# A Trainium2 megakernel: the second layer norm with all channels of a pixel in one partition, the inverse along x with its matrix as weights, and the residual added by matmuls

## The chip, the cores and the metric

One Trainium2 chip, eight cores. Each core computes one image of the batch of eight, with the same program and no traffic between cores. The metric is the device time in microseconds (us) of the slowest core. Engines: TensorE (PE, with PEld for its loads of weights), VectorE (DVE), ScalarE (ACT), GpSimd (POOL), SyncE (SP, which here only issues DMAs). All data are float32, and a matmul of that type stands in the trace as two instructions.

## The reference

Two blocks one after the other on an image of 64 x 64 pixels (y, x) and 16 channels. The first gates the image by an oriented pooling; it ends in x2. The second is this one, and the change lies in its latter half:

```
h  = ln(x2, g1, b1) @ w_te + b_te
F  = fft2(h)
fc = gelu(concat(real(F), imag(F)) @ w_fc + b_fc)
sp = real(ifft2(fc[..., :32] + 1j * fc[..., 32:]))
x1 = x2 + sp @ w_tp + b_tp
h2 = ln(x1, g2, b2) @ w_fe + b_fe          # ln over the 16 channels, eps 1e-3
d  = gelu(depthwise_conv_3x3(h2, w_dw) + b_dw)
out = x1 + d @ w_fp + b_fp
```

## The kernel before

The program is written engine by engine. Each engine runs its own list of instructions in order, and semaphores (`S("name")`) tie them together; that written order is all that sets the order of the work. On TensorE `mm(out, weights, moving, start, stop)` is a matmul, and `keep_clock(n)` issues n matmuls of zeros (128 x 128 by 128) whose result nobody reads: they fill times in which TensorE has nothing to do.

**Up to x2 and the first norm.** The first block fills the first 46 us. x2 lies as (half of the channels, y) on 128 partitions and (x, 8 channels) along the free axis: partitions 0 to 63 hold channels 0 to 7, 64 to 127 the others. POOL then makes x2b = x2 + b_tp (L516). The first norm sums eight channels per partition on VectorE and adds the two halves with a matmul by `half_mean`. Both of its matmuls are in `channel_sums` and `square_sums` (L1017 to L1027); `keep_clock(KEEP_NORM[0][2])` (L1033) covers the rest of it.

**The spectral part** (L1035 to L1096): transform along y into Y, along x into F, transposes FT, mixing G with a Gelu (ScalarE L626), the projection Z by w_tp, inverse along y (P_ps, copied to Pq by both engines), and inverse along x (o_ps). Between Z and the inverse along y stands `keep_clock(KEEP_Z)`, 5 of them (L1081), then the wait for the copies of Z (VectorE L379, and two on ScalarE). The inverse along x uses a channel of Pq as weights and the matrix inv_x as moving operand, 16 matmuls in two groups of 8. The first group (b = 0) can run as soon as the first copies are there; its result lies as x2 does, (half of the channels, y) by (channel, x).

**The second norm.** VectorE adds x2b to each quarter of channels (L842, x1) and sums over the channels of it (L844). TensorE adds the partition halves (`channel_sums(1, 2)`, 2 matmuls). VectorE centres (L805), ScalarE squares (L612), VectorE sums (L810), TensorE adds the halves again (`square_sums(1)`), VectorE adds eps (L813), ScalarE takes the reciprocal root (L615), VectorE refines it in three steps (L816 to L818) and scales into z2 (L820). ScalarE loads the table of the root ahead of it (L608), and that of Gelu behind it (L616). Between the two sums TensorE runs 32 matmuls that transpose x1 into the banks of the result, f_ps and f_late: the residual of the output (L1100 to L1104).

**The convolution.** z2 is transposed window by window. A window is 4 pixels along x with a neighbour on either side, 16 windows, for each half of the channels one matmul of 64 rows and 48 columns of weights (L1108 to L1116). VectorE and ScalarE copy 48 partitions x 512 each into zT (L851, L635). The convolution multiplies zT by cw for the three shifts along y, in three pieces (8, 4 and 4 windows), Gelu in between (L639), then `project` adds w_fp's product to f_ps and f_late, VectorE and ScalarE add b_fp (L854, L856, L641), and two DMAs write the result.

In the trace nearly all matmuls have line L860, the helper `mm`, and all copies of ScalarE L520, so they are told apart by their tiles and shapes. `spec_c` holds the matrices of the transforms, `late_w` and `front_w` weights, `place_c` and `turn_c` masks, `prod` is one tile in which most intermediate values of this part lie (x1, Pq, Z, F, dd, yout), `kept` one with x2b and the norm's values.

Of the kernel before, what the change touches and what calls it, by code (L numbers as in the profile page):

```python
# [133 lines left out]
def edge_rows():  # L134
# [8 lines left out]
    return m.reshape(EDGE_ROWS, -1)  # L143


def laid_out_weights(w):
# [38 lines left out]
    for h in range(2):  # L185
        rows = slice(64 * h, 64 * h + KH)
        half = z(PX + 2, CH, 3, PX, HID)
        for o in range(PX):
            for d in range(3):
                for dy in range(3):  # L190
                    half[o + d, :, dy, o] = f["w_dw"][dy, d]
        dw[rows] = half.reshape(KH, 3, PX, HID)
        fe[rows] = np.tile(f["w_fe"][CH * h:CH * h + CH], (PX + 2, 1))
        g2[rows] = np.tile(f["g2"][CH * h:CH * h + CH], PX + 2)[:, None]
# [964 lines left out]
```

## Time and profile before

| | |
|---|---|
| median of 3 runs | 90.73 us (90.62 to 90.78) |
| the profiled execution | 90.93 us |
| its span on the slowest core (core 2) | 89.1 us |
| spans of the other cores | 87.9 to 89.0 us |
| granted TensorE clock, mean by core | 0.991 to 1.000 |
| PE busy | 81.7 us (92%), 882 instructions |
| DVE busy | 47.5 us (53%) |
| ACT busy | 37.4 us (42%) |
| POOL busy | 29.2 us (33%) |

The span runs from the first to the last instruction of a core; the time of the execution has some more around it. Busy time of TensorE includes the keepers and is modelled at its end, so 92% does not say that TensorE does useful work all the time. The share of an engine is an average over all stages; what sets the time of a stage is read from the chain of waits and the timeline.

### The profile page before, as it was taken

How to read it: one execution, taken by the hardware profiler on the slowest of the kernel's cores; microseconds unless marked ns; L12 is line 12 of the kernel's file. 1: busy time of each engine (PE TensorE's matmuls, PEld its weight loads, DVE VectorE, ACT ScalarE, POOL GpSimd, SP SyncE). 2: the span in 40 equal slices, each digit the busy share in tenths (PEclk: the TensorE clock that was granted, in tenths of full speed). 3: DMA queues.
4: the chain of work that ended last, by engine and by line, in shares of the span. 5: the costliest groups of instructions: out<-in, count | busy, mean ns of one | idle time of the engine just before them, and what ended most of it. 6: DMA issues, size and time to landing. Idle time of an engine off the chain costs nothing.

```text
span 89.1 us, 2118 instructions; the slowest of 8 cores (87.9 to 89.1 us)
## 1 busy us (share of the span) xinstructions
PE 81.7 (92%) x882; PEld 55.4 (62%) x882; DVE 47.5 (53%) x120; ACT 37.4 (42%) x78; POOL 29.2 (33%) x52
## 2 busy tenths in 40 slices
PE   5998999999999999999997899879999999899950
PEld 5964975535545423336766799744999898845410
DVE  0000686999999999950118664640282864530320
ACT  4102238495899005010348362647432735523130
POOL 7400089979982989338302300000000000000000
PEclk9999999999999999999999999999999999999999
DMA  1989700220000000000000000000000000000022
GB/s 29 245 211 277 244 26 6 40 56 0 0 4 7 0 0 7 0 0 7 0 0 0 0 0 7 0 0 0 7 0 0 0 7 0 0 7 0 0 59 59
DMA packets 2286, 2.91 MB, mean 33 GB/s; under 512 B 1168, under 2 KB 1424, under 8 KB 2276
## 3 DMA queue, kind: packets, MB, share of 16 engines
q1 hardware_dynamic: 2132, 2.68, 11.9%
q8 instruction: 7, 0.11, 0.5%
q10 hardware_dynamic: 144, 0.09, 0.4%
q14 instruction: 3, 0.02, 0.1%
HBM read 2.49 MB, written 0.28 MB: 31 GB/s over the span
## 4 chain that ended last, share of the span: by engine, by line
PE 83%; DVE 8%; ACT 3%; issue 2%; ACTq 0%
PE bank L860 82%; DVE st L810 1%; DVE x L791 1%; DVE st L794 1%; PE bank L1055 1%; DVE kept L820 1%; ACT prod L604 1%; ACT prod L520 1%; ACT st L615 1%; ACT hid L528 1%; DVE st L816 1%; DVE st L817 1%; DVE st L818 1%; DVE st L813 1%; ACT prod L641 1%
## 5 line engine op out<-in xcount | busy, mean ns | idle before, releaser
L860 PE MATMUL bank<-clock_zeros 128*128 128x128 f32 x114 | 17.8, 310 | 1.0 <-DVE clock_zeros L653 1.0
L860 PEld LDWEIGHTS bank<-clock_zeros 128*128 128x128 f32 x114 | 15.7, 216 | 2.5 <-issue 1.2
L860 PE MATMUL bank<-near_diff,turn_c 64*64 64x512 f32 x60 | 16.6, 594 | 0.0
L860 PE MATMUL bank<-near_sum,turn_c 64*64 64x512 f32 x60 | 16.6, 594 | 0.0
L860 PEld LDWEIGHTS bank<-near_sum,turn_c 64*64 64x64 f32 x60 | 6.4, 132 | 6.5 <-issue 4.8
L860 PE MATMUL bank<-prod,place_c 128*64 128x512 f32 x40 | 9.2, 600 | 0.0
L767 DVE TENSOR_TENSOR prod<-kept,bank 128x512 f32<-128x512 f32 x12 | 7.8, 678 | 0.0
L520 ACT ACTIVATE prod<-bank 128x256 f32<-128x256 f32 (+1 forms) x10 | 4.3, 428 | 7.8 <-PE bank L860 6.9
L860 PE MATMUL bank<-near_sum,place_c 64*64 64x512 f32 x16 | 7.4, 602 | 0.1
L520 ACT ACTIVATE kept<-bank 128x512 f32<-128x512 f32 x12 | 6.8, 594 | 1.4 <-PE bank L860 1.4
L860 PE MATMUL bank<-projp,turn_c 64*64 64x512 f32 x16 | 7.3, 605 | 0.0
L860 PE MATMUL bank<-spec_c,prod 128*64 128x64 f32 (+1 forms) x224 | 7.1, 222 | 0.2 <-DVE prod L368 0.2
L860 PEld LDWEIGHTS bank<-spec_c,prod 128*64 128x64 f32 (+1 forms) x224 | 6.6, 129 | 0.4 <-ACT prod L520 0.3
L860 PEld LDWEIGHTS bank<-near_diff,turn_c 64*64 64x64 f32 x60 | 6.5, 132 | 0.0
L860 PE MATMUL bank<-zT,cw 112*128 112x256 f32 (+1 forms) x18 | 5.7, 459 | 0.1
L860 PEld LDWEIGHTS bank<-prod,place_c 128*64 128x64 f32 x40 | 2.6, 136 | 4.9 <-issue 4.0
L860 PEld LDWEIGHTS bank<-zT,cw 112*128 112x128 f32 x18 | 3.2, 189 | 2.6 <-issue 2.4
L379 DVE COPY prod<-bank 64x256 f32<-64x256 f32 x6 | 2.5, 420 | 4.3 <-PE bank L860 4.2
L860 PEld LDWEIGHTS bank<-late_w,prod 128*128 128x128 f32 x32 | 3.6, 192 | 0.8 <-ACT prod L626 0.8
L767 DVE TENSOR_TENSOR prod<-bank,weights 128x512 f32<-128x512 f32 x6 | 4.1, 682 | 0.0
L444 POOL TENSOR_TENSOR near_sum<-projp 128x512 f32<-128x512 f32 x1 | 1.3, 1262 | 8.3 <-ACT projp L520 8.3
L441 POOL TENSOR_TENSOR near_diff<-projp 128x512 f32<-128x512 f32 x3 | 3.8, 1275 | 0.0
(166 smaller groups left out, 134.3 us busy)
## 6 DMA issues: line engine op xcount, KB each, us to landing
late_w<-in_late SPq DMA_DIRECT2D x1, 720.0 KB, 6.9
spec_c<-in_spec SPq DMA_DIRECT2D x1, 416.0 KB, 6.7
win<-in_win SPq DMA_DIRECT2D x2, 198.0 KB, 3.4
turn_c<-in_turn SPq DMA_DIRECT2D x1, 256.0 KB, 5.5
img<-in_img SPq DMA_DIRECT2D x1, 256.0 KB, 6.2
out<-prod SPq DMA_DIRECT2D x2, 128.0 KB, 2.3
border<-border_scratch SPq DMA_DIRECT2D x2, 72.0 KB, 2.8
front_w<-in_front ACTq DMA_DIRECT2D x1, 89.0 KB, 3.5
```

Source lines behind the costliest of these rows:

```text
L379: return copy(dst, Z_ps[q][64 * kxh:64 * kxh + 64, :].rearrange("p (n r c i) -> p n r c i", n=8, r=2, i=2)[:, :, ri])
L441: pl.tensor_tensor(near_diff[:, n - 1, :], shifted(n), shifted(-n), ALU.subtract).then_inc(S("far_added"), 1)
L444: pl.tensor_tensor(near_sum[:, 0, :], shifted(1), shifted(-1), ALU.add).then_inc(S("next_added"), 1)
L520: copy = lambda dst, src, **kw: act.activation(dst, src, ACT.Copy, **kw)
L528: act.activation(hid[:, :, :].rearrange("p j y -> p (j y)"), conv_ps, ACT.Relu, bias=K("b3")).then_inc(S("hid_sb"), 1)
L604: act.activation(tg[:, 32 * h:32 * h + 32, :, :].rearrange("p x s c -> p (x s c)"), gate_ps[h][:, :], ACT.Tanh, scale=0.5).then_inc(S("tg_ ...
L615: act.activation(st[:, 4, :], st[:, 3, :], ACT.Abs_reciprocal_sqrt).then_inc(S(f"ln{i}_root"), 1)
L641: act.activation(yout[64:P, 256:512], f_late[64:P, 256:512], ACT.Identity, bias=K("b_fp")[64:P, :]).then_inc(S("y_sb1"), 1)
L767: v.tensor_tensor(pixels(prod[:, 1 + s, :]), pixels(turned), by_channel(weight), ALU.mult).then_inc(S("prod_made"), 1)
L791: v.scalar_tensor_tensor(out=x2[:, half, :], in0=sq[:, half, :], scalar=0.5, in1=img[:, half, :], op0=ALU.mult, op1=ALU.mult).then_inc(S(" ...
L794: ins = v.tensor_reduce(st[:, 0, half], x2[:, half, :], AX_X, ALU.add)
L860: mm = lambda o, l, rhs, start=True, stop=True: pe.matmul(o, l, rhs, start=start, stop=stop, skip_group_check=True)
```

## The change

The second norm gets another layout: the partition is (r, x), r being the half of the rows of the image, and the free axis is (y within the half, all 16 channels).

* The inverse along x takes `inv_x` as weights and Pq as moving operand: 4 matmuls of 256 columns in place of 16 of 64. It waits for all copies of Pq. The two pieces p of the result are rows 0 to 15 and 16 to 31 of each half of the image, in o_ps[0] (now bank 2) and o_ps[1] (bank 0).
* x2b is added by matmuls in the same accumulation: `residual(p)`, 16 matmuls each with x2b[:, :, c] as weights (64 columns, 8 values apart) and columns of the identity as moving operand (32 columns). `residual(0)` stands behind the first norm's matmuls, `residual(1)` behind Z.
* With all channels of a pixel in one partition both sums of the norm are complete on VectorE, so its two groups of matmuls with `half_mean` and the addition of eps from PSUM go. ScalarE now copies x1 out of PSUM; the root takes eps as a bias. The statistics are 32 wide, not 64.
* ScalarE's table of the root is asked for behind the last Gelu of G, not after the inverse along y.
* Windows are 4 rows of y with a neighbour row on either side and all 16 channels: 96 columns of weights, 16 matmuls in place of 32, alternating between the partition halves. Two windows reach into the other half of the image; each takes one more matmul with edge rows (`turned_back(4, ...)`, `turned_back(11, ...)`), and one row is scaled early by ScalarE for it (z2_edge). The copies into zT are 96 partitions x 256 for each engine. The convolution's three shifts run along x; its shapes stay.
* The output's residual from x1 takes 16 matmuls instead of 32, and waits for both copies of x1. `project(0)` is split between f_ps and f_late.
* Keepers: KEEP_Z 5 to 2; of the first norm's last 8 to 3; in the second norm 4, 2 and 6 become 3 and 5.
* One memset of one column (eps) is put on POOL near its start. Weights for the convolution, the mask rows and the host's unpacking of the result follow the new order of windows and channels. Not shown below: `norm` of both engines loses its index, since it serves the first norm alone.

```diff
@@ -22,10 +22,9 @@
 PX = 4
...
 KW = (PX + 2) * C
-KH = (PX + 2) * CH
 HP = H + 2
-KZ = 64 + KH
-EDGE_ROW, EDGE_ROWS = KH, 16
+EDGE_ROW, EDGE_ROWS = KW, 16
+KZ = EDGE_ROW + EDGE_ROWS
 BANK = 512
...
 PIO2_32 = float(np.float32(np.pi / 2))
@@ -56,8 +55,14 @@
...
 PIECES = [(6, 0, 8, 0), (7, 0, 4, 1), (4, 4, 4, 1)]
-KEEP_Z = 5
-KEEP_START, KEEP_TURN, KEEP_NEAR, KEEP_PART, KEEP_NORM = 10, 4, 1, (2, 1), ((8, 6, 8), (4, 2, 6))
+KEEP_Z = 2
+KEEP_START, KEEP_TURN, KEEP_NEAR, KEEP_PART, KEEP_NORM = 10, 4, 1, (2, 1), (8, 6, 3, 3, 5)
+CHANNEL_AT = [CH * (n // 4 % 2) + 4 * (n // 8) + n % 4 for n in range(C)]
+WINDOW_AT = [8 * (i // 4 % 2) + 4 * (i // 8) + i % 4 for i in range(NW)]
+Z_PAD = PX + 1
...
...
@@ -310,21 +312,22 @@
         Pq = old[:, 6144:7168].rearrange("p (b c n) -> p b c n", b=2, c=CH)
...
         tg = old[:, 8192:9216].rearrange("p (x s c) -> p x s c", s=2, c=CH)
-        x1, yout = old[:, 9216:9728].rearrange("p (x c) -> p x c", c=CH), old[:, 9728:10240]
+        x1, yout = old[:, 9216:9728].rearrange("p (y c) -> p y c", c=C), old[:, 9728:10240]
         spare = kept[:, :, :].rearrange("p d n -> p (d n)")
...
         zq = spare[:, 1536:2048].rearrange("p (q c x) -> p q c x", q=4, c=2)
-        z2 = sb("z2", P, W + 2, CH)
+        x1c, sq1 = (spare[:, i:i + 512].rearrange("p (y c) -> p y c", c=C) for i in (512, 1024))
+        z2 = sb("z2", P, H // 2 + 2 * Z_PAD, C)
         zT = sb("zT", KZ, NW, HP)
...
...
@@ -341,11 +344,11 @@
         taps_of = lambda b, i, n: blocks(b, i, 2 * n).rearrange("p (u t x) -> p u t x", u=2, t=n)
...
         rT_ps = [bank[2], bank[5]]
-        ln_ps = [[red[:, 256 + 128 * i + 64 * j:256 + 128 * i + 64 * j + 64] for j in range(2)] for i in range(2)]
+        ln_ps = [bank[4][:, 64 * j:64 * j + 64] for j in range(2)]
...
         G_ps, Z_ps, P_ps = [[bank[4], bank[7]], [bank[0], bank[1]]], [bank[5], bank[6]], [[bank[3], bank[4]], [bank[7], bank[1]]]
-        o_ps, zT_ps, f_ps, f_late = [bank[0], bank[5]], [bank[1], bank[5]], bank[3], bank[0]
+        o_ps, zT_ps, f_ps, f_late = [bank[2], bank[0]], [[bank[1], bank[5]], [bank[0], bank[4]]], bank[3], bank[2]
...
...
@@ -624,15 +628,30 @@
                 for n, h in enumerate((1, 0)):
...
                     act.activation(G[:, q, h, :], G_ps[q][h][:, :], ACT.Gelu, bias=K("b_fc")).then_inc(S("G_sb"), 1)
+            act.activation(touch[:, :], clock_zeros[:, 0:1], ACT.Abs_reciprocal_sqrt, bias=1.0)
             act.wait_ge(S("Z_ps"), 2)
...
             results(act, copy, 0, "P", P_out)
-            norm(1)
+            piece = [slice(16 * p, 16 * p + 16) for p in range(2)]
+            for p in range(2):
+                act.wait_ge(S("o_ps"), p + 1)
+                act.wait_ge(S("ln1_sum"), p + 1)
+                copy(x1[:, piece[p], :].rearrange("p y c -> p (y c)"), o_ps[p][:, 0:256]).then_inc(S("x1_made"), 1)
+            for p in range(2):
+                act.wait_ge(S("ln1_centred"), p + 1)
+                act.activation(sq1[:, piece[p], :], x1c[:, piece[p], :], ACT.Square).then_inc(S("ln1_squared"), 1)
+            act.wait_ge(S("eps_made"), 1)
+            act.wait_ge(S("ln1_square_sum"), 2)
+            act.activation(st[:, 4, 0:32], st[:, 2, 0:32], ACT.Abs_reciprocal_sqrt, bias=eps[:, :], scale=1.0 / C).then_inc(S("ln1_root"), 1)
+            act.wait_ge(S("tail_clear"), 2)
+            act.wait_ge(S("ln1_scale"), 1)
+            act.activation(z2[:, Z_PAD + H // 2 - 1, :], x1c[:, H // 2 - 1, :], ACT.Copy, scale=st[:, 7, H // 2 - 1:H // 2]).then_inc(S("z2_edge"), 1)
+            act.activation(touch[:, :], clock_zeros[:, 0:1], ACT.Gelu)
             act.wait_ge(S("tail_clear"), 2)
...
                 act.wait_ge(S("zT_ps"), b + 1)
-                copy(zT[0:KH, 8 * b:8 * b + 8, 1:H + 1], zT_ps[b][0:KH, :].rearrange("k (w y) -> k w y", w=8)).then_inc(S("zT_sb0"), 1)
+                copy(zT[0:KW, 8 * b:8 * b + 4, 1:W + 1], zT_ps[b][0][0:KW, 0:256].rearrange("k (w x) -> k w x", w=4)).then_inc(S("zT_sb0"), 1)
             for i, (at, w, n, half) in enumerate(PIECES):
...
...
@@ -835,23 +854,36 @@
                         Z_out(copy, q, kxh, ri).then_inc(S("Z_sb"), 1)
...
-            v.wait_ge(S("x2b_made"), 1)
-            for q in range(2):
-                quarter = slice(4 * q, 4 * q + 4)
-                v.wait_ge(S("o_ps"), q + 1)
-                v.tensor_tensor(x1[:, :, quarter], o_ps[q][:, 0:256].rearrange("p (c x) -> p x c", c=4), x2b[:, :, quarter], ALU.add).then_inc(S("x1_made"), 1)
-                v.wait_ge(S("x1_made"), q + 1)
-                v.tensor_reduce(st[:, q, :], x1[:, :, quarter], AX_X, ALU.add).then_inc(S("ln1_sum"), 1)
+            piece = [slice(16 * p, 16 * p + 16) for p in range(2)]
+            for p in range(2):
+                v.wait_ge(S("o_ps"), p + 1)
+                v.tensor_reduce(st[:, 0, piece[p]], o_ps[p][:, 0:256].rearrange("p (y c) -> p y c", c=C), AX_X, ALU.add).then_inc(S("ln1_sum"), 1)
+            for p in range(2):
+                v.wait_ge(S("ln1_sum"), p + 1)
+                v.wait_ge(S("x1_made"), p + 1)
+                v.scalar_tensor_tensor(out=x1c[:, piece[p], :], in0=st[:, 0, piece[p]].unsqueeze(2).to_broadcast([P, 16, C]), scalar=-1.0 / C, in1=x1[:, piece[p], :],
+                                       op0=ALU.mult, op1=ALU.add).then_inc(S("ln1_centred"), 1)
+            for p in range(2):
+                v.wait_ge(S("ln1_squared"), p + 1)
+                v.tensor_reduce(st[:, 2, piece[p]], sq1[:, piece[p], :], AX_X, ALU.add).then_inc(S("ln1_square_sum"), 1)
+            v.wait_ge(S("ln1_square_sum"), 2)
+            ve, y0, a, b, y = (st[:, n, 0:32] for n in range(3, 8))
+            step(v.tensor_scalar(ve, st[:, 2, 0:32], 1.0 / C, EPS, ALU.mult, ALU.add))
+            v.wait_ge(S("ln1_root"), 1)
+            step(v.tensor_tensor(a, y0, y0, ALU.mult))
+            step(v.scalar_tensor_tensor(out=b, in0=a, scalar=-0.5, in1=ve, op0=ALU.mult, op1=ALU.mult))
+            v.scalar_tensor_tensor(out=y, in0=b, scalar=1.5, in1=y0, op0=ALU.add, op1=ALU.mult).then_inc(S("ln1_scale"), 1)
+            v.wait_ge(S("ln1_scale"), 1)
             v.wait_ge(S("tail_clear"), 2)
-            norm(1, x1, [(z2[:, 1 + a:1 + b, :], slice(a, b)) for a, b in ((0, W // 2 + 1), (W // 2 + 1, W))], lambda xs: xc[:, xs, :],
-                 lambda y, xs: across(y[:, xs]), "z2_made")
+            for r0, r1 in ((0, 17), (17, 31)):
+                v.tensor_tensor(z2[:, Z_PAD + r0:Z_PAD + r1, :], x1c[:, r0:r1, :], y[:, r0:r1].unsqueeze(2).to_broadcast([P, r1 - r0, C]), ALU.mult).then_inc(S("z2_made"), 1)
             for b in range(2):
                 v.wait_ge(S("zT_ps"), b + 1)
-                copy(zT[64:KZ, 8 * b:8 * b + 8, 1:H + 1], zT_ps[b][64:KZ, :].rearrange("k (w y) -> k w y", w=8)).then_inc(S("zT_sb1"), 1)
+                copy(zT[0:KW, 8 * b + 4:8 * b + 8, 1:W + 1], zT_ps[b][1][0:KW, 0:256].rearrange("k (w x) -> k w x", w=4)).then_inc(S("zT_sb1"), 1)
             v.wait_ge(S("f_ps"), 1)
-            v.tensor_scalar(yout[0:64, :], f_ps[0:64, :], K("b_fp")[0:64, :], None, ALU.add).then_inc(S("y_sb0"), 1)
+            v.tensor_scalar(yout[0:64, 0:256], f_ps[0:64, 0:256], K("b_fp")[0:64, :], None, ALU.add)
+            v.tensor_scalar(yout[0:64, 256:512], f_late[0:64, 256:512], K("b_fp")[0:64, :], None, ALU.add).then_inc(S("y_sb0"), 1)
             v.wait_ge(S("f_ps"), 2)
...
...
@@ -1014,23 +1046,29 @@
                 if q % 2 == 1:
...
-            def channel_sums(i, sums):
-                keep_clock(KEEP_NORM[i][0], bank[(5, 1)[i]])
-                for q in range(sums):
-                    pe.wait_ge(S(f"ln{i}_sum"), q + 1)
-                    ins = mm(ln_ps[i][0], K("half_mean"), st[:, q, :], q == 0, q == sums - 1)
-                ins.then_inc(S(f"ln{i}_ps"), 1)
-            def square_sums(i):
-                keep_clock(KEEP_NORM[i][1], bank[(5, 1)[i]])
-                pe.wait_ge(S(f"ln{i}_square_sum"), 2)
-                mm(ln_ps[i][1], K("half_mean"), st[:, 2, :]).then_inc(S(f"ln{i}_ps"), 1)
+            ident = K("ident")
+            def residual(p):
+                by_row = ident.rearrange("k (h y) -> k h y", h=2)
+                for c in range(CH):
+                    for r in range(2):
+                        y = 32 * r + 16 * p
+                        dst = o_ps[p][64 * r:64 * r + 64, 0:256].rearrange("x (y b h c) -> x b h c y", b=2, h=2, c=4)[:, c // 4, :, c % 4, :]
+                        mm(dst, x2b[:, :, c], by_row[:, :, y:y + 16], c == 0, False)
             pe.wait_ge(S("spec_loaded"), 16)
-            channel_sums(0, 1)
-            square_sums(0)
-            keep_clock(KEEP_NORM[0][2], bank[5])
+            keep_clock(KEEP_NORM[0], bank[5])
+            pe.wait_ge(S("ln0_sum"), 1)
+            mm(ln_ps[0], K("half_mean"), st[:, 0, :]).then_inc(S("ln0_ps"), 1)
+            keep_clock(KEEP_NORM[1], bank[5])
+            pe.wait_ge(S("ln0_square_sum"), 2)
+            mm(ln_ps[1], K("half_mean"), st[:, 2, :]).then_inc(S("ln0_ps"), 1)
+            pe.wait_ge(S("dcrow_sb"), 1)
+            pe.wait_ge(S("x2b_made"), 1)
+            residual(0)
+            keep_clock(KEEP_NORM[2], bank[5])
             half_rows = lambda h: slice(64 * h, 64 * h + 64)
...
...
@@ -1078,6 +1116,7 @@
                         ins = mm(Z_ps[q][:, at:at + 64], G[:, q, h, P * kg:P * kg + P], K("tp"))
...
+            residual(1)
             keep_clock(KEEP_Z)
...
             pe.wait_ge(S("Z_sb1"), 2)
@@ -1087,40 +1126,51 @@
                     for ri in range(2):
...
                 ins.then_inc(S("P_ps"), 1)
+            for e in range(2):
+                pe.wait_ge(S(f"P_sb{e}"), 2)
+            for p in range(2):
+                for r in range(2):
+                    y = 32 * r + 16 * p
+                    ins = mm(o_ps[p][half_rows(r), 0:256].rearrange("x (y c) -> x c y", c=C), K("inv_x"), Pq[:, :, :, y:y + 16].rearrange("k b c y -> k (b c) y"), False, True)
+                ins.then_inc(S("o_ps"), 1)
+            keep_clock(KEEP_NORM[3], bank[6])
+            pe.wait_ge(S("x1_made"), 2)
+            for i in range(NW):
+                r, at, y = i // 4 % 2, 64 * (i // 8), PX * (WINDOW_AT[i] % 8)
+                mm((f_ps, f_late)[r][at:at + 64, 64 * (i % 8):64 * (i % 8) + 64], x1[half_rows(r), y:y + PX, :].rearrange("p y c -> p (y c)"), ident[half_rows(r), half_rows(r)], i % 4 == 0, False)
+            keep_clock(KEEP_NORM[4], bank[6])
+            def turned_back(i, r, first, start, stop):
+                dst = zT_ps[i // 8][i // 4 % 2][0:KW, 64 * (i % 4):64 * (i % 4) + 64]
+                return mm(dst, z2[half_rows(r), first:first + PX + 2, :].rearrange("p y c -> p (y c)"), ident[half_rows(r), half_rows(r)], start, stop)
+            pe.wait_ge(S("z2_edge"), 1)
+            turned_back(4, 0, Z_PAD + H // 2 - 1, True, False).then_inc(S("beyond"), 1)
+            pe.wait_ge(S("z2_made"), 1)
+            turned_back(11, 1, 0, True, False).then_inc(S("beyond"), 1)
             for b in range(2):
-                for e in range(2):
-                    pe.wait_ge(S(f"P_sb{e}"), b + 1)
-                for c in range(4):
-                    for ch in range(2):
-                        ins = mm(o_ps[b][half_rows(ch), 64 * c:64 * c + 64], Pq[:, b, 4 * ch + c, :], K("inv_x"))
-                ins.then_inc(S("o_ps"), 1)
-            channel_sums(1, 2)
-            for w in range(NW):
-                for h in range(2):
-                    rows, at = slice(64 * h, 64 * h + 64), 64 * (w // 8) + 32 * h
-                    own = f_late if w >= 12 else f_ps
-                    mm(own[at:at + 32, 64 * (w % 8):64 * (w % 8) + 64], x1[rows, PX * w:PX * w + PX, :].rearrange("p x c -> p (x c)"), K("ident")[rows, rows], w % 8 == 0 or w == 12, False)
-            square_sums(1)
-            keep_clock(KEEP_NORM[1][2])
-            for w in range(NW):
-                if w % 8 == 0:
-                    pe.wait_ge(S("z2_made"), w // 8 + 1)
-                for h in range(2):
-                    rows = slice(64 * h, 64 * h + 64)
-                    ins = mm(zT_ps[w // 8][64 * h:64 * h + KH, 64 * (w % 8):64 * (w % 8) + 64],
-                             z2[rows, PX * w:PX * w + PX + 2, :].rearrange("p x c -> p (x c)"), K("ident")[rows, rows])
-                if w % 8 == 7:
-                    ins.then_inc(S("zT_ps"), 1)
+                pe.wait_ge(S("z2_made"), b + 1)
+                for n in ((0, 4, 1, 5, 2, 6, 3, 7), (3, 7, 0, 4, 1, 5, 2, 6))[b]:
+                    i = 8 * b + n
+                    if i in (4, 11):
+                        pe.wait_ge(S("beyond"), b + 1)
+                    ins = turned_back(i, n // 4, Z_PAD - 1 + PX * (WINDOW_AT[i] % 8), i not in (4, 11), True)
+                ins.then_inc(S("zT_ps"), 1)
...
                 cols = slice(64 * w, 64 * w + 64 * n)
-                mm((f_late if w else f_ps)[64 * half:64 * half + 64, cols], K("fp"), dd[:, half, cols], False, True).then_inc(S("f_ps"), 1)
+                if i == 0:
+                    mm(f_ps[0:64, 0:256], K("fp"), dd[:, 0, 0:256], False, True)
+                    ins = mm(f_late[0:64, 256:512], K("fp"), dd[:, 0, 256:512], False, True)
+                else:
+                    ins = mm((f_late if w else f_ps)[64:P, cols], K("fp"), dd[:, 1, cols], False, True)
+                ins.then_inc(S("f_ps"), 1)
...
...
```

## Rows read from the trace of the kernel before

**Rows 1.** The chain that ended last (start, us, what), with one row of the page

```profile
PEclk9999999999999999999999999999999999999999
...
69.54 4.71 PE bank L860 x98
...
78.14 7.74 PE bank L860 x24
```

**Rows 2.** Timeline from 60 to 90 us: start, us, engine, line, operation, tiles, count

```profile
63.99 2.68 DVE L379 COPY prod<-bank 64x256 f32<-64x256 f32 x6 [4.16 <-PE bank L860]
65.57 1.33 PE L860 MATMUL bank<-clock_zeros 128*128 128x128 f32 x10
65.77 0.80 ACT L520 ACTIVATE prod<-bank 64x256 f32<-64x256 f32 x2 [2.45 <-PE bank L860]
66.84 2.55 PE L860 MATMUL bank<-spec_c,prod 128*64 128x64 f32 x80
...
69.54 0.69 PE L860 MATMUL bank<-spec_c,prod 128*64 128x64 f32 x16 [0.15 <-DVE prod L368]
70.15 1.16 PE L860 MATMUL bank<-clock_zeros 128*128 128x128 f32 x8
70.30 0.41 DVE L842 TENSOR_TENSOR prod<-bank,kept 128x256 f32<-128x256 f32 x1
71.15 0.56 PE L860 MATMUL bank<-st,spec_c 128*128 128x64 f32 x4
71.64 1.79 PE L860 MATMUL bank<-spec_c,prod 64*32 64x64 f32 x64
...
74.53 0.26 ACT L615 ACTIVATE st<-st 128x64 f32<-128x64 f32 x1 [1.51 <-DVE st L813]
74.81 1.28 ACT L616 ACT_TABLE_LOAD   x1
75.34 0.22 DVE L818 SCALAR_TENSOR_TENSOR st<-st 128x64 f32<-128x64 f32 x1
...
76.09 1.99 PE L860 MATMUL bank<-spec_c,z 64*48 64x64 f32 x64 [0.46 <-DVE z L820]
...
85.36 0.49 DVE L856 TENSOR_SCALAR prod<-bank,late_w 64x256 f32<-64x256 f32 x1 [1.32 <-PE bank L860]
```

**Rows 3.** Timeline of TensorE in other stretches: rows that give a pace

```profile
8.98 1.80 PE L860 MATMUL bank<-front_w,win 96*64 96x32 f32 x56
...
40.46 1.09 PE L860 MATMUL bank<-place_c,ends 128*64 128x64 f32 x16
...
44.61 1.95 PE L860 MATMUL bank<-late_w,rT 128*64 128x256 f32 x16
45.74 0.60 ACT L604 ACTIVATE prod<-bank 128x512 f32<-128x512 f32 x1 [0.93 <-PE bank L860]
...
61.95 3.79 PE L860 MATMUL bank<-late_w,prod 128*128 128x64 f32 x32
```

**Rows 4.** Timeline: the first norm's end, strided copies, four quarters of the array

```profile
19.31 0.61 PE L860 MATMUL bank<-near_sum,place_c 64*64 64x512 f32 x1
19.33 0.64 PE L860 MATMUL bank<-near_diff,turn_c 64*64 64x512 f32 x1
19.76 0.59 PE L860 MATMUL bank<-near_sum,place_c 64*64 64x512 f32 x1
...
48.40 1.32 POOL L516 TENSOR_TENSOR kept<-x,late_w 128x512 f32<-128x512 f32 x1 [5.29 <-DVE x L791]
51.22 0.43 PE L860 MATMUL bank<-st,spec_c 128*128 128x64 f32 x2 [0.36 <-DVE st L810]
53.69 1.97 PE L860 MATMUL bank<-spec_c,kept 128*64 128x128 f32 x32 [0.19 <-DVE kept L820]
54.83 0.38 ACT L520 ACTIVATE prod<-bank 128x256 f32<-128x256 f32 x1 [1.11 <-PE bank L860]
56.63 0.60 DVE L362 COPY prod<-bank 128x256 f32<-128x256 f32 x1 [0.51 <-PE bank L860]
```

More of the change, by code:

```diff
@@ L184, in laid_out_weights @@
     dw, fe, g2 = z(P, 3, PX, HID), z(P, HID), z(P, 1)
-    for h in range(2):
[L186 to L194, printed above, removed]
+    for o in range(PX):
+        for dy in range(3):
+            at = C * (o + dy)
+            for dx in range(3):
+                dw[at:at + C, dx, o] = f["w_dw"][dy, dx]
+    fe[0:KW] = np.tile(f["w_fe"][CHANNEL_AT], (PX + 2, 1))
+    g2[0:KW] = np.tile(f["g2"][CHANNEL_AT], PX + 2)[:, None]
     late["dw"], late["fe"], late["g2"] = dw.reshape(P, -1), fe, g2
     wd, bd = z(P, HID), z(P, HID)
-    for dy in range(3):
-        for e, dx in enumerate([0, 0, 1, 2, 2]):
-            wd[EDGE_ROW + 5 * dy + e] = f["w_dw"][dy, dx, 0]
+    for dx in range(3):
+        for e, dy in enumerate([0, 0, 1, 2, 2]):
+            wd[EDGE_ROW + 5 * dx + e] = f["w_dw"][dy, dx, 0]
     bd[EDGE_ROW + EDGE_ROWS - 1] = f["b_dw"]
@@ L432, in _ @@
             pl.memset(projp[:, :, :], 0.0).then_inc(S("projp_clear"), 1)
+            pl.memset(eps[:, :], EPS).then_inc(S("eps_made"), 1)
             pl.memset(z2[:, :, :], 0.0).then_inc(S("tail_clear"), 1)
@@ L604, in _, with norm @@
                 act.activation(tg[:, 32 * h:32 * h + 32, :, :].rearrange("p x s c -> p (x s c)"), gate_ps[h][:, :], ACT.Tanh, scale=0.5).then_inc(S("tg_sb"), 1)
-            def norm(i):
+            def norm():
                 act.activation(touch[:, :], clock_zeros[:, 0:1], ACT.Abs_reciprocal_sqrt, bias=1.0)
@@ L820, in norm @@
                     v.tensor_tensor(d, src(xs), wide(y, xs), ALU.mult).then_inc(S(done), 1)
-            norm(0, x2, [(zq[:, a:a + 2].rearrange("p q c x -> p q x c"), slice(a, a + 2)) for a in (0, 2)],
+            norm(x2, [(zq[:, a:a + 2].rearrange("p q c x -> p q x c"), slice(a, a + 2)) for a in (0, 2)],
                  lambda qs: xc[:, :, :].rearrange("p x (q c) -> p q x c", c=2)[:, qs],
@@ L1155 @@
     r = _run(nc, [{"in_" + k: a for k, a in m.items()} for m in per_core], core_ids=list(range(NCORES)))
-    split = [r.results[c]["out_0"].reshape(2, 2, PX, CH, NW // 2, H) for c in range(NCORES)]
-    return np.stack([s.transpose(5, 0, 4, 2, 1, 3).reshape(H, W, C) for s in split])
+    place = np.ix_(*(np.argsort(a) for a in (WINDOW_AT, CHANNEL_AT)))
+    split = [r.results[c]["out_0"].reshape(2, PX, C, NW // 2, W).transpose(0, 3, 2, 1, 4).reshape(NW, C, PX, W) for c in range(NCORES)]
+    return np.stack([s[place].transpose(0, 2, 3, 1).reshape(H, W, C) for s in split])
```

41 lines of the change are left out of this document (20 added, 21 removed).

## Prediction

> **What bounds the kernel now.** Executions are compared as follows: the profiled execution took 90.93 us, with a span of 89.1 us on its slowest core and 1.8 us around it; the median of the runs shown is 90.73 us, 0.20 less. I work inside the span and carry the shift over to the median.
>
> I read the chain of waits first [rows 1]. From the x inverse at 69.54 on TensorE (PE) carries it for 4.71 us; then six short steps of VectorE (DVE) and ScalarE (ACT) follow, 64 transposing instructions at 76.09, and the convolution from 78.14 to the end. What lies behind 78.14 keeps its shapes in the change, so my question is one: when does the convolution start? The granted clock in the slices is full, 9 in every one [rows 1], and all durations below are of that level, 2.4 GHz.
>
> The timeline of 63 to 79 us [rows 2] shows the stretch that is rewritten. A matmul of this kernel stands in the trace as two instructions. The inverse along x of the second half starts at 69.54, VectorE adds and sums two column halves (L842, L844), TensorE sums channels over the partition halves, then centre, square (L612), sum (L810), a second TensorE sum, L813, the root (L615), three steps to L818, and the scaling L820 that lets the transposes go at 76.09: 6.55 us from the inverse to there, 8.60 to the convolution.
>
> **The prices.** Pace is start to start, (busy less one duration)/(count less one), with the mean duration of one (220 ns for these; 280 ns at 128 columns of weights). Weights of 64 columns alternating between the two column halves, 32 moving columns: (1.80-0.22)/55 = 0.0287 us per instruction [rows 3]. The same column half each time, 64 moving: (1.09-0.22)/15 = 0.058. Weights of 128 columns, 64 moving: (3.79-0.28)/31 = 0.113. Clock keepers: (1.33-0.28)/9 = 0.117 [rows 2]. Going from full weights to half ones costs 0.21 from start to start (71.43 to 71.64), back to full ones 0.14 (last start 69.54+0.69-0.22 = 70.01, keeper at 70.15) [rows 2, 3]. Into the convolution: last transposing start 76.09+1.99-0.22 = 77.86, so 0.28.
>
> **Part 1, residual(0).** 16 matmuls of the shape of the first price go in ahead of the first norm's last keepers, which fall from 8 to 3. After the second sum starts its second instruction at about 51.33 [rows 4]: +0.21, 31 x 0.0287 = 0.89, +0.14, 6 keepers (0.59), +0.21 = 53.37. The data for L1039 came in time for a start at 53.69 [rows 4], so 0.3 us is spare: cost nothing; without that cover each extra us here is on the path. The waits for dcrow and x2b in front of it are free: POOL's x2b was done at 49.7 [rows 4]; nothing but TensorE's own queue stands behind them. The new memset of one column on POOL lies at the start of its list, ahead of work that waits for the first copies; I cost it at nothing, and if POOL were late there, at its own time of well under the 1.32 of POOL's 128x512 row [rows 4].
>
> **Part 2, residual(1) and KEEP_Z 5 to 2.** Last inverse-mix instruction starts at 61.95+3.79-0.28 = 65.46 [rows 3]. +0.21, +0.89, +0.14, four keepers 0.35, +0.21: the y inverse starts at 67.26 where it started at 66.84 [rows 2]. Its data (VectorE's L379 ends 63.99+2.68 = 66.67) are earlier, so **+0.42** is on the path. Bounds: if the switches cost nothing, +0.0; the upper one is in the rivals.
>
> **Part 3, inverse along x.** It keeps its start at the copies of the y inverse: 69.54+0.42 = 69.96 (call this t = 0; before, the first half ran under the y inverse). Four matmuls of 256 columns. The gate's ones of that shape start at 44.61 and their reader at 45.74, 1.13 for two pairs [rows 3], and their pace is (1.95-0.39)/15 = 0.104 an instruction, so a pair (four of them) streams 0.42. So piece 0 is ready at 0.70, piece 1 at 1.13.
>
> **Part 4, the norm.** Ops of 128x256 cost 0.38 on ScalarE and 0.42 on VectorE, 64-wide ones 0.23 and 0.26; between 64 and 256 that is about 1 ns a column, so 32-wide ones 0.19 and 0.24. Sums: second 1.14 to 1.56. Copies to x1 wait for the sums: second 1.58 to 1.97. Centring of piece 1 to 2.42, square to 2.81, sum to 3.25, root 3.27 to 3.51, three steps of 0.22 to 4.16, first scaling (272 columns, 0.44) to **4.62**, edge row by ScalarE to 4.40. This was 6.51 from the x inverse to L820's first half done. Both TensorE sums and L813 are gone. ScalarE's two table loads: the root's moves behind the last Gelu of L626, into 2.45 us in which ScalarE was idle before its copy at 65.77 [rows 2]: nothing. Gelu's goes behind the edge row: 4.42, 1.28 and 0.20, to **5.90**; its zT copies wait for it.
>
> **Part 5, TensorE beside it.** This is where I expect the new bound. Its 16 residual matmuls into f use weights of 64 rows and 64 columns, four in a row at the same place of the array, and wait for x1: start 2.01, 31 x 0.058 = 1.80, +0.14, ten keepers 1.06, +0.21: the transposes start at **5.22**, though the data were there at 4.66. They are 18 matmuls, 36 instructions, with 96 columns of weights, on two row halves in turn. Lower bound of the pace: today's, (1.99-0.22)/63 = 0.028, with 64 moving columns too, set by these; upper if the two halves still run side by side: 96/128 of 0.113, halved, 0.0425. I take 0.037, nearer the upper, since the wider weights are the new thing. Last start 5.22+35x0.037 = 6.52, +0.28: convolution at 6.80. The copies don't hold it: 20 instructions to 5.92, +0.26, and 96x256 instead of 48x512 in 0.42, so 6.65.
>
> **Sum.** 69.96+6.80 = 76.76 against 78.14: **-1.4 us**. Project(0) becomes two halves of the same columns, and VectorE's bias two ops of 256 columns (0.49 each [rows 2]) for one of 512, under the later pieces of the convolution; without that cover they would cost at most 0.49. So 90.93-1.4 = 89.5, and 89.3 for the median. Best ends of all terms: +0.0 for part 2, and the x1 matmuls at 0.0287, so that the data at 4.66 and the table load at 5.90 (copy, start at 6.33) decide: 69.54+6.33 = 75.87, -2.3, 88.4. Worst ends with the mechanism right: 0.0425 and 0.1 of slips in the norm, -1.1, 89.7.
>
> **A rule against it.** The new residual matmuls read weights x2b[:, :, c], one 4-byte value every 32 bytes, and write PSUM one value every 64 bytes; no row has such weights. The row of L995 writes PSUM every 32 bytes at 0.058 for 64 moving columns [rows 3], which is what 64 columns stream (0.052: a quarter of the 0.208 that 256 take, two at a time, by the gate's pace), so strided writing seems free. For the weights the nearest rows are VectorE's and ScalarE's copies with values that far apart, 0.60 and 0.61 instead of 0.42 and 0.38 [rows 4]: less about 0.16 fixed, 1.7 to 2 times per element.
> The Trainium skill, page "SBUF — State Buffer", section "Door 1: The DMA port swizzle (why [64,N] ≈ [32,N])", says that an SBUF reader keeps full bandwidth only with at least two accesses in a 16-byte line, and that any non-contiguous PSUM pattern significantly slows matmuls. Its PSUM half would make residuals and x inverse dearer, and the L995 row disagrees with it at 0.058 against 0.052. Its SBUF half would bring rival C below, at 90.8 or more; no row here shows it for TensorE's weights.
>
> **The rivals.** *A, 0.60: as summed*, TensorE's queue bounds the norm, 88.9 to 89.8.
> *B, 0.20: TensorE is not late.* The x1 matmuls or switches are cheaper than priced, the data chain and the Gelu table decide: 88.4 to 88.9. For it: its pieces overlap elsewhere (four 512-column instructions on four quarters start within 0.02 us, at 19.31 to 19.33, and the next at 19.76 [rows 4]). Against: four in a row here use one quarter.
> *C, 0.10, the other side: strided weights.* Place: residual(0) and residual(1). At a factor f each costs 0.89(f-1) more, the first less its 0.3 spare. The gain of 1.4 is used up at f = 1.96; at 2, 90.8, no change; at 2.5, +2.4, 91.7, slower. The copies' 1.7 to 2 speak for it, but their engines are not TensorE's weight reader.
> *D, 0.06: transposes don't pair*, since weights of 96 columns cover both column halves: 0.085 each, last start 8.20, convolution at 8.48, 78.44, +0.3: 91.0. Against: the four quarters just named.
> *E, 0.04:* anything else, such as the granted clock falling in the gap before the x inverse, 0.15 now [rows 2] and some 0.6 when the first half no longer fills it; the 0.46 before 76.09 left it full.
> That the sums stay is excluded: the matmuls and L813 are struck.
>
> **Numbers.** The likeliest case gives 89.3. A and B hold 0.8; the range 88.4 to 90.2 spans them and lets C in for small f (1.5 costs 0.6). About 0.2% (0.18 us) is what a measurement can tell. Faster: A, B, part of C and E, 0.83; same: 0.05 (C near 2); slower: C, D, E, 0.12.
>
> **What would show it.** The y inverse starts 0.4 later; the 32 residual instructions take 0.9 us each time (1.8 or more: C); first z2 about 4.6 after the x inverse's start; keepers still running when z2 is done (A) or TensorE waiting for z2 (B); 36 transposing instructions in 1.3 to 1.5 us (3: D); convolution start to end as before, 7.7 us. I am wrong if the convolution starts within 0.3 us of 78.14, or if its own part changes by over 0.3.

## The result and the profile after

The changed kernel takes 93.66 us (93.21 to 94.04, 4 runs), the one before 90.75 beside it: 1.033 of its time, interval 1.027 to 1.040. I had forecast 89.3 and a range of 88.4 to 90.2. It is slower. The median is that of all four runs; the ratio is taken from the three of them that count as fast (93.21, 94.03 and 94.04).

The first thing to look at is the list of cores: span and mean granted clock.

```profile
core 5: 92.2 us, clock 0.963
core 6: 90.8 us, clock 0.981
core 7: 92.2 us, clock 0.963
```

Before, all cores had 0.99 or more; on core 5, the lowest with 0.991, the granted clock is 1.00 in every stretch up to 80 us, and what is missing lies behind that, in the end of the kernel. In the kernel after it comes in steps: 0.981 is a core on which it fell once, 0.963 one on which it fell twice. In another run of the same kernel cores 1 and 3 kept 1.000 and had spans of 89.5 and 88.8 us, while core 7 at 0.963 had 92.2. The metric is the slowest core.

Core 7 by stretches of 2 us (from the profile's view of windows; the third number from the right is the granted clock):

```profile
50.00:52.00 2.00, 1.72 (x26) 1.66 (x26) 1.08 (x5) 0.97 (x2) 0.00 (x0) 1.00 0.00 0
52.00:54.00 2.00, 2.00 (x20) 1.90 (x18) 1.13 (x3) 0.77 (x2) 0.00 (x0) 0.71 0.04 8
54.00:56.00 2.00, 2.00 (x20) 1.83 (x20) 0.00 (x0) 0.00 (x0) 0.00 (x0) 0.50 0.00 0
56.00:58.00 2.00, 2.00 (x54) 2.00 (x52) 0.85 (x2) 0.77 (x2) 0.00 (x0) 0.94 0.00 0
...
68.00:70.00 2.00, 2.00 (x28) 1.84 (x28) 0.18 (x1) 0.11 (x1) 0.00 (x0) 0.98 0.00 0
70.00:72.00 2.00, 2.00 (x40) 2.00 (x42) 0.12 (x1) 0.12 (x1) 0.00 (x0) 0.50 0.00 0
72.00:74.00 2.00, 1.50 (x30) 1.35 (x26) 0.72 (x2) 0.64 (x2) 0.00 (x0) 0.67 0.00 0
```

Twice the clock is at 1.2 GHz, half of its full 2.4, for some 3.4 us. What ran ahead of both falls shows in the timeline of the same core (TensorE, with the ops that matter):

```profile
50.28 0.43 PE L892 MATMUL bank<-st,spec_c 128*128 128x64 f32 x2 [0.36 <-DVE st L829]
50.64 2.12 PE L892 MATMUL bank<-spec_c,kept 128*64 128x32 f32 x32
52.69 1.55 PE L892 MATMUL bank<-clock_zeros 128*128 128x128 f32 x6
54.17 2.96 PE L892 MATMUL bank<-spec_c,kept 128*64 128x128 f32 x32
56.97 2.03 PE L892 MATMUL bank<-spec_c,prod 128*64 128x64 f32 x64
59.78 1.06 PE L1093 MATMUL bank<-spec_c,prod 128*128 128x128 f32 x8 [0.78 <-ACT prod L524]
...
63.46 3.79 PE L892 MATMUL bank<-late_w,prod 128*128 128x64 f32 x32
...
67.18 2.11 PE L892 MATMUL bank<-spec_c,kept 128*64 128x32 f32 x32
69.22 0.71 PE L892 MATMUL bank<-clock_zeros 128*128 128x128 f32 x4
69.86 3.63 PE L892 MATMUL bank<-spec_c,prod 128*64 128x64 f32 x64
74.11 1.08 PE L892 MATMUL bank<-prod,spec_c 128*64 128x256 f32 x8 [0.62 <-DVE prod L371]
...
76.19 1.54 PE L892 MATMUL bank<-spec_c,prod 64*64 64x64 f32 x32
77.66 1.38 PE L892 MATMUL bank<-clock_zeros 128*128 128x128 f32 x10
78.82 0.31 ACT L649 ACTIVATE z<-kept,st 128x16 f32<-128x16 f32 x1 [0.84 <-DVE st L875]
79.18 2.00 PE L892 MATMUL bank<-spec_c,z 64*96 64x64 f32 x36
81.24 4.11 PE L892 MATMUL bank<-zT,cw 112*128 112x512 f32 x12
```

Both runs of residual matmuls (128x32, x32) take 2.1 us instead of the 1.1 that I had priced: (2.12-0.29)/31 = 0.059 us an instruction, both at a granted clock of 1.00. Then the clock falls, in the keepers behind the first run (6 in 1.55 us; 0.94 at full clock), and within the y inverse behind the second (64 instructions in 3.63; 2.08 at full clock).

The stages against [rows 2 to 4], start to start, on this core:

| stage | before | after | difference |
|---|---|---|---|
| second sum of the first norm to the transform along y | 2.47 | 3.89 | +1.42 |
| from there to the transposes FT (58.30 before) | 4.61 | 5.61 | +1.00 |
| Z to the y inverse | 4.89 | 6.40 | +1.51 |
| y inverse to the x inverse (before: its second half) | 2.70 | 4.25 | +1.55 |
| x inverse to the convolution | 8.60 | 7.13 | -1.47 |

The sum is +4.0, and this core came to its first row 0.94 sooner (50.28 against 51.22), so +3.1, as the spans have it (92.2 against 89.1). The new norm gave its gain. It was lost ahead of it, in part to the slow residual matmuls and in part to the clock; e10, below, tells the two apart.

### The profile page after: what moved, and what is told of

Same layout as the page of the kernel before. It is cut to its first block, busy times and chain, and to the rows that moved or that the text cites. A ratio compares the mean times of both kernels' runs of the same rounds, so it can differ in the third digit from the quotient of the medians.

```text
span 92.2 us, 2032 instructions; the slowest of 8 cores (90.7 to 92.2 us)
## 1 busy us (share of the span) xinstructions
PE 84.7 (92%) x834; PEld 58.5 (63%) x834; DVE 46.4 (50%) x119; ACT 38.2 (41%) x81; POOL 29.4 (32%) x53
## 4 chain that ended last, share of the span: by engine, by line
PE 83%; DVE 7%; ACT 4%; issue 2%; ACTq 0%; DVEq 0%
PE bank L892 82%; ACT prod L524 1%; DVE st L868 1%; DVE st L829 1%; DVE st L813 1%; DVE x L810 1%; PE bank L1093 1%; ACT prod L608 1%; ACT hid L532 1%; ACT prod L660 1%; DVE kept L864 0%; DVE prod L368 0%; DVE st L860 0%; DVE prod L371 0%; DVE kept L824 0%
## 5 line engine op out<-in xcount | busy, mean ns | idle before, releaser
L892 PE MATMUL bank<-clock_zeros 128*128 128x128 f32 x90 | 15.4, 325 | 1.0 <-DVE clock_zeros L672 1.0
L892 PEld LDWEIGHTS bank<-clock_zeros 128*128 128x128 f32 x90 | 13.3, 228 | 2.8 <-issue 1.6
L524 ACT ACTIVATE prod<-bank 128x256 f32<-128x256 f32 (+1 forms) x12 | 5.1, 425 | 13.2 <-PE bank L892 10.9
L892 PE MATMUL bank<-spec_c,kept 128*64 128x32 f32 (+1 forms) x96 | 7.2, 311 | 0.0
L892 PEld LDWEIGHTS bank<-spec_c,kept 128*64 128x64 f32 x96 | 6.7, 209 | 0.4 <-issue 0.2
```

What stands on the lines that cost most here:

```text
L524: copy = lambda dst, src, **kw: act.activation(dst, src, ACT.Copy, **kw)
L892: mm = lambda o, l, rhs, start=True, stop=True: pe.matmul(o, l, rhs, start=start, stop=stop, skip_group_check=True)
```

## The experiments

Theory S: weights lying 32 bytes apart halve the pace, and the clock falls behind them. The rivals were the shape of the matmuls (K), the spaced PSUM writes (P) and the new order of the norm (L).

**e1, weights side by side.** POOL writes x2b channel by channel.

```diff
+x2c = spare[:, 0:512].rearrange("p (c x) -> p c x", c=CH)
...
-pl.tensor_tensor(x2b[:, :, :], x2[:, :, :], bias("b_tp"), ALU.add).then_inc(S("x2b_made"), 1)
+pl.tensor_tensor(x2c[:, :, :].rearrange("p c x -> p x c"), x2[:, :, :], bias("b_tp"), ALU.add).then_inc(S("x2b_made"), 1)
...
-                        mm(dst, x2b[:, :, c], by_row[:, :, y:y + 16], c == 0, False)
+                        mm(dst, x2c[:, c, :], by_row[:, :, y:y + 16], c == 0, False)
```

> The changed kernel with x2b stored channel by channel, so that the residual's weights lie side by side instead of 32 bytes apart; all else as it is. Theory S (spacing of the weights: it doubles the pace of the residual matmuls, and the slow run of them is what drops the granted clock): pace 0.029 us an instruction instead of 0.064, clock 1.000 on all cores, 89.3 to 89.8 us. Rival K (the shape: 32 moving columns on half of the array drop the clock however the weights lie): pace 0.029, but some cores still at 0.96 to 0.98, 90.5 us or more. Rival P (the spaced writes into PSUM set the pace): pace stays over 0.055, 93 us or more.

Measured: 90.03 us against 90.85, ratio 0.989 (0.987 to 0.992), clock 0.993 to 1.000 in the profiled execution, and 1.00 on its core of 0.993 in every stretch up to 84 us. Its timeline of TensorE:

```profile
65.60 1.12 PE L893 MATMUL bank<-spec_c,kept 128*64 128x32 f32 x32
66.66 0.71 PE L893 MATMUL bank<-clock_zeros 128*128 128x128 f32 x4
67.30 2.08 PE L893 MATMUL bank<-spec_c,prod 128*64 128x64 f32 x64
70.00 1.08 PE L893 MATMUL bank<-prod,spec_c 128*64 128x256 f32 x8 [0.62 <-DVE prod L372]
```

The pace is (1.12-0.22)/31 = 0.029, and with the very same shapes, PSUM pattern and order the falls are gone. For TensorE only the spacing of the weights differs from the change, so none of K, P and L explains it by itself. The time is 0.2 above the upper end that I had expected.

**e2, no residual matmuls** (both calls of `residual` out, keepers back to 8 and 5, the x inverse starts its own sums; x2b is missing from x1).

> The changed kernel without its 32 residual matmuls into the x inverse's result (x2b is left out of x1), keepers back to 8 and 5 in those places. It prices the new norm alone. S and K: the y inverse starts as before, 5.0 us from the x inverse's start to the transposes and 7.1 to the convolution instead of 8.6: 89.2 us, clock 1.000. Rival L (the new layout of the norm brings the loss itself): 91 us or more, or a clock below 0.99.

Measured: 89.45 against 90.85, ratio 0.984 (0.982 to 0.986), clock 0.995 or more. The norm alone is worth 1.4 us, the 1.47 of the table. L falls.

**e3 and e4, the residual matmuls alone in the kernel before.** The code added behind `square_sums(0)` and ahead of KEEP_Z (there with bank 1), keepers 8 to 3 and 5 to 2:

```diff
+def extra(p, unused):
+    for c in range(CH):
+        for r in range(2):
+            y = 32 * r + 16 * p
+            dst = unused[64 * r:64 * r + 64, 0:256].rearrange("x (y b h c) -> x b h c y", b=2, h=2, c=4)[:, c // 4, :, c % 4, :]
+            mm(dst, x2b[:, :, c], by_row[:, :, y:y + 16], c == 0, False)
```

In e4 the weights are `x2b[:, 8 * c:8 * c + 8, :]` flattened, 64 values side by side.

> The kernel before, with the residual matmuls added in the same two places but into banks nobody reads, and the keepers cut to 3 and 2 as in the change. S: both runs of them take 2.0 us, the first pushes the transform along y by 0.7 to 0.9, the second the y inverse by 1.5, and cores lose the clock: 93.2 us without, 94 to 96 with the fall, clock 0.96 to 0.98 on most cores. Rival L: 91.2 us and clock 1.000, since the new norm isn't there.

> As the last one, but the same number of weights is read from places side by side (other values of x2b, a product nobody reads). S: pace 0.029, first run hidden, second costs 0.4: 91.1 us, clock 1.000. K: pace 0.029, but some cores lose the clock: 92 us or more. P: pace as in the last one.

Measured: e3 94.72, ratio 1.044 (1.039 to 1.049); e4 91.49, ratio 1.007 (1.005 to 1.009), clock 0.991 or more. The cores of e3:

```profile
core 1: 90.5 us, clock 0.994
core 2: 92.4 us, clock 0.974
core 3: 92.0 us, clock 0.981
core 4: 90.2 us, clock 0.996
core 5: 93.0 us, clock 0.979
```

The falls come without anything of the new norm, and spacing alone makes the difference of 3.2 us between e3 and e4. e4 is 0.4 above the 91.1 that I had written; its y inverse starts 5.41 us behind Z, +0.52 where I had +0.4.

**e5, the prices.** Groups of 16 instructions between keepers in the kernel before, with other weights, PSUM patterns and moving columns; one run.

> The kernel before with a price list in the first norm: groups of 8 matmuls (16 instructions) of 64 weights and 32 moving columns on alternating column halves, six keepers between groups, results nobody reads. Weights 1, 2, 4 and 8 values apart with moving and PSUM patterns of the residual; then weights 1 and 8 apart with dense PSUM and dense moving columns; then dense weights with moving values 8 apart. Theory S (only the weights' spacing costs): 0.029 us an instruction at 1, 0.06 to 0.065 at 8 whatever the PSUM pattern is; at 2 and 4 either 0.029 (the Trainium skill's page SBUF — State Buffer, section Door 1, would have it at 2, where two values share 16 bytes) or between. Theory B (the spacing costs per value from 2 on): 0.06 at 2 and 4 too. Theory P (PSUM pattern): the fifth group is quicker than the first and the sixth than the fourth. The time of the whole says nothing.

TensorE's timeline; the groups in the order of the list (weights 1, 2, 4, 8 apart; dense with 1, with 8; moving values 8 apart):

```profile
52.95 0.66 PE L860 MATMUL bank<-spec_c,kept 128*64 128x32 f32 x16
53.54 1.60 PE L860 MATMUL bank<-clock_zeros 128*128 128x128 f32 x12
55.07 0.67 PE L860 MATMUL bank<-spec_c,kept 128*64 128x32 f32 x16
...
57.21 1.15 PE L860 MATMUL bank<-spec_c,kept 128*64 128x32 f32 x16
...
59.83 1.15 PE L860 MATMUL bank<-spec_c,kept 128*64 128x32 f32 x16
...
62.44 0.66 PE L860 MATMUL bank<-spec_c,kept 128*64 128x32 f32 x16
...
64.57 1.15 PE L860 MATMUL bank<-spec_c,kept 128*64 128x32 f32 x16
...
67.18 0.68 PE L860 MATMUL bank<-kept 128*64 128x32 f32 x16
```

Less one duration (0.22 in the short groups, 0.29 in the long ones) over 15: 0.029 at 1 and 2 apart, 0.058 at 4 and 8. The price is a step: with float32 weights 16 or 32 bytes apart the instructions follow one another at half the pace. Dense PSUM columns change neither group, and moving values 8 apart cost next to nothing here: (0.68-0.22)/15 = 0.031, with 32 of them. The Trainium skill's rule (SBUF — State Buffer, Door 1: full rate with two accesses in a 16-byte line) agrees with the weights, which keep the pace at 2 apart and lose it at 4. A stride of 4 float32, which the same passage calls free, is not free here: 0.058. The rule's other half, that a PSUM pattern that isn't contiguous significantly slows matmuls, disagrees with the fifth group, 0.66 dense, where the first has 0.66 with writes 64 bytes apart. Nor does the new x inverse show it, whose 256 columns go 64 bytes apart too: (1.08-0.39)/7 = 0.099 an instruction, where the gate's take 0.104 [rows 3].

**e6, spaced but full.** What about slow weights drops the clock? e6 is e3 with `mm(unused[..., 128 columns], x2b[:, :, c], ident)`: as slow, but with 128 columns to stream where the residual has 32.

> As e3_before_spaced, but each added matmul streams 128 moving columns instead of 32, so that the array has work for most of the time in which the spaced weights load. Theory A (sparse streaming is what drops the clock): pace stays 0.06 to 0.065, clock 1.000 on all cores, 92 us, as the cores of e3 that kept their clock (spans 90.2 to 90.5). Rival W (slow loading of weights drops the clock itself): most cores at 0.97 to 0.98, 94.5 us.

Measured: 93.37 against 90.92, ratio 1.027 (1.023 to 1.031), clock 0.992 or more on all cores of all four runs. Its windows and the run itself (an instruction now (2.22-0.29)/31 = 0.062):

```profile
51.00:53.00 2.00, 1.76 (x24) 1.70 (x26) 1.08 (x5) 1.01 (x2) 0.00 (x0) 1.00 0.00 0
53.00:55.00 2.00, 2.00 (x27) 1.76 (x26) 1.09 (x3) 0.73 (x2) 0.00 (x0) 1.00 0.04 8
```

```profile
51.24 0.43 PE L860 MATMUL bank<-st,spec_c 128*128 128x64 f32 x2 [0.36 <-DVE st L810]
51.60 2.22 PE L860 MATMUL bank<-spec_c,kept 128*64 128x128 f32 x32
53.76 0.94 PE L860 MATMUL bank<-clock_zeros 128*128 128x128 f32 x6
54.62 1.97 PE L860 MATMUL bank<-spec_c,kept 128*64 128x128 f32 x32
```

The stretch is as long as in e3 and has four times the columns, and the clock stays. W falls. (These matmuls also write dense PSUM columns, so that e6 by itself does not part the number of columns from the spaced writes. In e1, e4 and e7 the spaced writes stand at the quick pace, and the clock stays; spaced writes at the slow pace with many columns were not run.) The time misses the 92 that I had written: I took it from spans of e3's undisturbed cores, and the stages say +0.91 (51.24 to 54.62 against 2.47) and +1.62, which is the 2.5 measured.

**e7, side by side but twice as many** (`for c in 2 * list(range(CH))` in e4): narrow work for the same 2 us.

> As e4_before_in_line, with every added matmul done twice: runs of 1.9 us with side-by-side weights and 32 moving columns, as long as the spaced ones. Theory A: at 0.029 an instruction the array streams twice as much per us as with spaced weights, clock 1.000; first run ends 0.6 late, second 0.9 later than in e4: 92.9 us. Rival D (two us of such narrow work drop the clock at any pace): cores at 0.98 or below, 94 us or more.

Measured: 93.08, ratio 1.024 (1.019 to 1.029), clock 1.000 on all cores of the profiled execution and 0.996 or more in the others. D falls too: 32-column matmuls for 2.06 us at 0.029 an instruction leave the clock up; for 2.1 us at 0.059 most cores lose it.

**e9 and e10, the change itself with the clock kept.** e9 replaces `dst` and the moving operand of `residual` by `o_ps[p][64 * r:64 * r + 64, 0:128]` and the whole identity; e10 is the changed kernel once more beside it.

> The changed kernel with its spaced residual weights as they are, but each of its residual matmuls streams the whole identity (128 moving columns) into a dense stretch of the same bank, so that x1 is no longer the reference's. The two runs of residual matmuls take 2.1 us as before. Theory A (the change loses 0.8 us to the spaced weights and all the rest to the granted clock): clock 0.99 to 1.000 on all cores, 91.5 to 91.9 us, 1.010 of the kernel before. Rival L (the clock falls for something else in the new order, such as the gap ahead of the x inverse): cores at 0.96 to 0.98, 93 us or more.

> The changed kernel as it is, beside the last one on the same chip: 93.2 to 94.0 us, cores at 0.96 to 0.98 beside others at 1.000.

Measured: e9 92.01, ratio 1.014 (1.011 to 1.016), clock 0.991 or more; e10 93.56, ratio 1.030 (1.027 to 1.033), seven cores at 0.980 or 0.981 and one at 1.000. e9 is 0.1 above my upper end: its stages give 3.38 - 2.47 = 0.91 and 6.51 - 4.89 = 1.62, less 1.48. The 1.55 us between e10 and e9 are the least that the clock costs, since e9's longer columns take some time themselves. How much shows on the core of e10 that kept its clock, core 3 (span 89.0, clock 1.000):

```profile
50.21 0.43 PE L892 MATMUL bank<-st,spec_c 128*128 128x64 f32 x2 [0.36 <-DVE st L829]
50.57 2.11 PE L892 MATMUL bank<-spec_c,kept 128*64 128x32 f32 x32
...
53.48 1.97 PE L892 MATMUL bank<-spec_c,kept 128*64 128x128 f32 x32
...
61.75 3.79 PE L892 MATMUL bank<-late_w,prod 128*128 128x64 f32 x32
...
68.15 2.08 PE L892 MATMUL bank<-spec_c,prod 128*64 128x64 f32 x64
70.86 1.08 PE L892 MATMUL bank<-prod,spec_c 128*64 128x256 f32 x8 [0.62 <-DVE prod L371]
...
77.98 4.11 PE L892 MATMUL bank<-zT,cw 112*128 112x512 f32 x12
```

This is the change itself at full clock. Its stages are 3.27 (+0.80 against before), 6.40 (+1.51), 2.71 (nothing) and 7.12 (-1.48), and between the transform along y and Z nothing changed: +0.8 in all. So of the 2.7 us that e10 loses, the slow residual matmuls with their switches cost 2.3, the norm gives back 1.5, and the rest, some 1.8 to 1.9, is the clock.

**e8, a version that beats both.** e1 still holds the y inverse by keepers (67.30, data ready at 66.7). With `KEEP_Z = 0`:

> e1_weights_in_line with KEEP_Z at 0: the keepers behind the second residual run held the y inverse (start 67.30, data ready at 66.7). It starts at 66.8 instead: 0.5 less than e1, 89.5 us, ratio to the kernel before 0.985, clock as in e1. Rival: the gap before it or the missing keepers cost some cores the clock: 90 us or more.

Measured: 89.26 us against 90.92, ratio 0.983 (0.979 to 0.986), clock 1.000 on all cores of the profiled execution. TensorE:

```profile
61.94 3.79 PE L893 MATMUL bank<-late_w,prod 128*128 128x64 f32 x32
65.66 1.12 PE L893 MATMUL bank<-spec_c,kept 128*64 128x32 f32 x32
66.73 2.08 PE L893 MATMUL bank<-spec_c,prod 128*64 128x64 f32 x64
69.42 1.08 PE L893 MATMUL bank<-prod,spec_c 128*64 128x256 f32 x8 [0.61 <-DVE prod L372]
```

4.79 us from Z to the y inverse, where the kernel before needed 4.89: the residual matmuls take the keepers' place for nothing.

## Why the prediction was wrong

**The step that failed** is the price of parts 1 and 2: 0.0287 us an instruction, taken from a row whose weights lie side by side, for weights 32 bytes apart. It measured 0.059. By the stages at full clock (e10, core 3) that costs 0.80 and 1.51 us instead of 0 and 0.42. In part 1 the cover of 0.3 us was gone at once, as the text said it would be.

**Rival C was the right one, at a tenth.** It named the place and the mechanism. The factor is 2.0 (e5: 0.058 by 0.029), for which it gave 90.8, no change; 93.66 was measured. Most of what is missing is the clock. The rest, some 0.7 us by stages, is there at full clock too: part 1 cost 0.80 for C's 0.59, part 2 1.51 for 1.31, and the norm gave 1.48 for 1.80. The chance was too small: the nearest rows for spaced values, copies at 1.7 to 2 times per element, spoke for just this, the Trainium skill's page (SBUF — State Buffer, Door 1) spoke for it, and I set both behind the argument that those engines are not TensorE's reader. No row showed TensorE's reader with spaced weights, so nothing had spoken against it.

**The second step that failed: the clock was put at nothing.** I took all durations at the full clock, had a fall only in E, at 0.04 with others, and looked for it in idle gaps. Those gaps (0.62 us ahead of the x inverse) are there in e1, e2 and e8 at full clock. It fell behind a stretch in which TensorE was busy without a pause by its row, yet streamed 32 columns every 0.059 us. C priced a stretch of slow loads by its length alone; that stretch had a second price, 1.55 us at the least (e10 less e9) and some 1.8 by stages. In the runs the fall came with few columns at a slow pace, and not with either alone; nothing here shows more of its working.

**The norm** came out nearly as summed. From the x inverse to the convolution 7.13 us for my 6.80, of 8.60 before.
* Part 3: the first sum starts 0.69 behind the x inverse (74.80 in the trace after), forecast 0.70.
* Part 4: the edge row is ready at 5.02 us, forecast 4.40, and the first z2 rows at 5.09, forecast 4.62. Small ops were longer (edge row 0.31 for 0.24, root 0.32 for 0.24), and in front of each instruction that waits for two semaphores the chain has about 0.08 us where it has 0.02 in front of others: five such places stand in it, +0.3.
* Part 5 was wrong in who is late. The x1 matmuls ran at (1.54-0.22)/31 = 0.043, not 0.058; the keepers ended 0.09 ahead of the edge row (79.04 and 79.13), and TensorE waited for ScalarE: B, not A. So the transposes started at 5.07, ahead of my 5.22. But the transposes with 96 columns of weights took (2.00-0.25)/35 = 0.050, above my upper end of 0.0425 (not paired, D, would be 0.085). That they run in pairs fits the pace; nothing here took the pairs apart. (The copies' 6.65 at the end of part 5 adds up to 6.60; nothing hangs on it.)
* ScalarE's table loads were hidden, as forecast. The convolution to the end is 7.74 us in both.

**Part 2's switches** of 0.14 to 0.21 fit: in e1, where the pace is as priced, the y inverse starts 5.41 us behind Z, +0.52 for my +0.42. With the pace as I had it the change would thus be e1: 90.03 us, inside my range and 0.7 above its centre.

## What to carry to other kernels

Price a matmul by its weights' layout as well as its shape: float32 weights 16 or 32 bytes apart went at half the pace here, and a tile that is written by an engine with time to spare can be written in the order in which TensorE loads it. A stretch of slow weight loads with few columns each cost TensorE its clock for what followed here, though its busy share says 90% or more; read the granted clock of every core right behind it. When keepers are replaced by real work, look at the granted clock behind it and not only at the time that it fills; and keepers left behind such work may then be in the way, as in e8.

## What the runs showed that I had not expected

The price of spacing is a step between 2 and 4 float32 values, with nothing more at 8, and is the weights' alone: 32 moving values 8 apart (0.68 us for 16 instructions) and PSUM writes 16 values apart (0.66, dense 0.66) cost next to nothing. And the falls don't hit all cores of one execution, nor the same place: in the profiled execution of the change core 1 fell once, within 54 to 58 us, core 0 once, within 68 to 72, and cores 5 and 7 in both places, so the slowest of eight cores nearly always carries one. What decides which core is spared was not tested.
